# A fused attention, Mamba and mixture-of-experts kernel: the last state's read-out given to GpSimd and a DMA, small weights loaded in three groups, new order tables

**Trace summary.** The page is one execution under the profiler, slowest core; times in us unless marked ns, Lnnn a source line. Parts: engine busy times, 40 slices in busy tenths (PEclk is TensorE's granted clock), DMA queues, the critical chain, the costliest instruction groups (busy, mean ns, idle before and its releaser), DMA issues. The chain is left out here.

```text
span 1750.7 us, 24213 instructions
## 1 busy us (share of the span) xinstructions
PE 1542.9 (88%) x8688; PEld 1082.4 (62%) x8688; DVE 1396.8 (80%) x2149; ACT 1116.2 (64%) x1749; POOL 819.8 (47%) x475
## 2 busy tenths in 40 slices
...
GB/s 208 123 62 97 17 11 74 124 95 58 20 139 118 82 17 87 136 89 43 41 135 102 81 26 96 134 91 24 63 126 106 64 20 118 132 86 10 1 1 10
DMA packets 45140, 134.12 MB, mean 77 GB/s; under 512 B 5578, under 2 KB 26572, under 8 KB 44892
## 3 DMA queue, kind: packets, MB, share of 16 engines
...
## 5 line engine op out<-in xcount | busy, mean ns | idle before, releaser
L441 PE MATMUL YP<-W,HH 128*128 128x256 f16 (+1 forms) x3840 | 640.6, 320 | 40.8 <-DVE Z L1061 32.8
L441 PEld LDWEIGHTS YP<-W,HH 128*128 128x128 f16 (+1 forms) x3840 | 518.7, 138 | 142.1 <-issue 52.3
L441 PE MATMUL HP<-ZNT,W 128*128 128x384 f16 x3072 | 540.7, 329 | 20.4 <-DVE ZNT L995 8.5
L936 DVE TENSOR_TENSOR_SCAN ST<-DA,MP 128x768 f32<-128x768 f32 x256 | 447.6, 1749 | 34.5 <-DMA U<-ST 10.8
L1132 POOL TENSOR_TENSOR ST<-ST,CB 128x1536 f32<-128x1536 f32 x120 | 426.8, 3557 | 82.4 <-DVE ST L936 74.8
L1171 POOL TENSOR_TENSOR HH<-HF,HH 128x768 f16<-128x768 f32 x128 | 216.8, 1710 | 499.5 <-DVE HF L1014 499.5
L441 PEld LDWEIGHTS HP<-ZNT,W 128*128 128x128 f16 x3072 | 296.9, 98 | 241.1 <-ACT HH L735 17.5
L709 ACT ACTIVATE DA<-DEL,CHAN 128x383 f32<-128x383 f32 x512 | 269.2, 602 | 32.6 <-DVE ST L936 31.8
L923 DVE TENSOR_TENSOR MP<-DU,MP 128x768 f32<-128x768 f32 x256 | 245.2, 958 | 43.1 <-PE MP L441 30.7
L735 ACT ACTIVATE HH<-HP,UNSCALE 128x384 f32<-128x384 f32 x256 | 143.4, 578 | 189.7 <-PE HP L441 167.8
L1061 DVE SCALAR_TENSOR_TENSOR Z<-YP,COMB,Z 128x256 f32<-128x256 f32 x384 | 175.1, 474 | 99.5 <-PE YP L441 98.3
...
## 6 DMA issues: line engine op xcount, KB each, us to landing
U<-ST POOLq DMA_DIRECT2D x105, 768.0 KB, 6.0
CB<-rows_c SPq DMA_DIRECT2D x128, 192.0 KB, 3.1
...
```

The lines of the kernel that those rows point to most:

```text
L441: return nc.tensor.matmul(out_, lhsT, rhs, start=(k == 0), stop=(k == n - 1))
L936: v.tensor_tensor_scan(wide(ST[:, s % RING, own, :]), wide(DA[:, n % DAS, own, :]), DB, 0.0, ALU.mult, ALU.add).then_inc(scanned, 1)
```

**Old kernel.**

- time, median of 3 runs: 1753.84 us (1750.72 to 1758.47)
- time of the profiled execution, and its span: 1752.59 us, 1750.7 us
- TensorE matmul busy: 1542.9 us (88%)
- VectorE busy: 1396.8 us (80%)
- ScalarE busy: 1116.2 us (64%)
- GpSimd busy: 819.8 us (47%)
- mean granted TensorE clock, as a share of full speed: 0.941
- accumulating DMA `sum`: issues, KB each: 105, 768

**Task.**

```python
# h: [8, 384, 256] = attention-free token mixing of x (256 rows) next to txt (128 rows)
h = h + mamba(layernorm(h)) ; h = h + ffn(layernorm(h))

def mamba(x):                        # D_IN 512, D_STATE 16, T 384
    x_in, z = split(x @ W_in)
    xc = silu(causal_conv4(x_in) + conv_b)
    dt, Bm, Cm = split(xc @ W_x)
    delta = softplus(dt @ W_dt + b_dt)
    for t in range(T):               # h: [512, 16]
        h = h * exp(delta[t][:, None] * A) + (delta[t] * xc[t])[:, None] * Bm[t]
        y[t] = sum_s h[:, s] * Cm[t, s] + xc[t] * D
    return layernorm(x + (y * silu(z)) @ W_out)

def ffn(z):                          # 2 loops over 8 experts, D 256, F 512
    for _ in range(2):
        zn = rmsnorm(z); comb = routing_weights(zn)
        z = z + sum_e comb[:, e] * (silu(zn @ w1[e].T) @ w2[e].T)
    return z
```

**Modification.** The last state goes the way of the other fifteen: GpSimd multiplies it by C, and it is added up by TensorE (item 0) or by a DMA (items 1 to 7). VectorE's `finish` only multiplies the total by the gate. The counts in the waits follow. The small weights are loaded in three groups with a semaphore each, item 0's text is loaded behind the first group, and each consumer waits for its own group. The order tables of all engines are replaced.

```diff
     "DVE": """   (START, its head)
-        mask tok_kv.0 w1_max.0 tok_kv.1 tok_kv.2 tok_kv.3 w1_max.1 w1_max.2 tok_y.0 tok_y.1 w1_max.3 tok_stats
-        tok_norm w1_max.4 tok_x2 w1_max.5 conv.0 w1_max.6 conv.1 w1_max.7 conv.2 conv.3 w2_max.0 w1_top bc xb.0
+        mask tok_kv.0 tok_kv.1 tok_kv.2 tok_kv.3 pick tok_y.0 tok_y.1 w1_max.0 w1_max.1 w1_max.2 tok_stats
+        tok_norm w1_max.3 tok_x2 w1_max.4 w1_max.5 w1_max.6 w1_max.7 conv.0 conv.1 conv.2 conv.3 w2_max.0
...
     "SP": """   (START, its head)
-        w1_load.0 w2_plain.1 w1_load.1 w2_plain.3 w1_load.2 w1_load.3 w1_load.4 txt_load w1_load.5 w1_load.6
-        w2_plain.5 w2_load.0 w1_load.7 w2_load.2 c_rows x_load+ w2_plain.7 w2_load.4 w2_load.6 c_load.0
+        w1_load.0 w1_load.1 w1_load.2 w2_plain.1 w2_plain.3 w2_plain.5 w2_plain.7 txt_load+ w1_load.3 w1_load.4
+        w1_load.5 x_load+ w1_load.6 w1_load.7 w2_load.0 w2_load.2 w2_load.4 w2_load.6 w1_again.0 w1_again.1
...
     "DVE": """   (PERIOD, around finish)
-        scan.15.1- conv.0 conv.1 finish.0- finish.1- add.12.1-- conv.2 add.12.2-- h_scale.14.0-- out_stats.0-
+        add.12.1-- scan.15.1- conv.0 conv.1 conv.2 conv.3 finish.0- finish.1- h_scale.14.0-- h_scale.14.1--
...
     "POOL": """   (PERIOD, around the last state)
-        c_times.13- sum.13- low_h.12.0-- low_h.12.1-- c_times.14- sum.14- low_h.14.0-- low_h.14.1-- pow3- pow4-
+        low_h.12.0-- low_h.12.1-- c_times.14- sum.14- c_times.15- sum.15- low_h.14.0-- low_h.14.1-- pow3- pow4-
...
-        LATER = [(IDENT[:, :], ident), (OW[:, :, :], out_w), (WRES[:, :, :], w_res), (ROW[:, :, :], rows),
-                 (WIN[:, :, :], w_in), (CHAN[:, :, :], chan), (WX[:, :, :], w_x), (WDT[:, :], w_dt),
-                 (PICKF[:, :], pick), (WRF[:, :, :], w_route), (NW[:, :], norm_w), (WOUT[:, :, :], w_out),
-                 (LOWER[:, :], lower)]
+        LATER = [[(IDENT[:, :], ident), (OW[:, :, :], out_w), (WRES[:, :, :], w_res), (ROW[:, :, :], rows)],
+                 [(WIN[:, :, :], w_in), (CHAN[:, :, :], chan), (WX[:, :, :], w_x), (WDT[:, :], w_dt), (PICKF[:, :], pick)],
+                 [(WRF[:, :, :], w_route), (NW[:, :], norm_w), (WOUT[:, :, :], w_out), (LOWER[:, :], lower)]]
...
-            for dst, src in LATER:
-                sp.dma_start(dst, src).then_inc(weights_in, 16)
+            for group, loaded in zip(LATER, weights_in):
+                for dst, src in group:
+                    sp.dma_start(dst, src).then_inc(loaded, 16)
+                if loaded is weights_in[0]:
+                    sp.dma_start(H1[:, 0, LB, :], txt[0]).then_inc(txt_in[0], 16)
...
                 elif stage == "c_load":
                     n = S * i + k[0]
                     sp.wait_ge(c_out, 16 * (i + 1))
-                    if k[0] == 1 and i:
-                        sp.wait_ge(y_gated, 2 * i)
-                    elif n >= CBS:
-                        sp.wait_ge(hc_made, (S - 1) * i + max(k[0] - 1, 0))
+                    if n >= CBS:
+                        sp.wait_ge(hc_made, n - CBS + 1)
...
                     for m in range(M):
-                        mm = matmul(Y_SUM[m], IDENT[:, :], ST[:, (n - 1) % RING, m, :] if n else Y[:, m, :], n, S)
+                        mm = matmul(Y_SUM[m], IDENT[:, :], ST[:, (n - 1) % RING, m, :] if n else Y[:, m, :], n, S + 1)
                     mm.then_inc(y_in_psum, 1)
...
                 elif stage == "tap":
...
                     if i == 1:
                         act.wait_ge(y_in_psum, S - 1)
                     elif i:
-                        act.wait_ge(y_summed, 16 * ((S - 1) * (i - 1) - 1))
+                        act.wait_ge(y_summed, 16 * (S * (i - 1) - 2))
...
                 elif stage == "finish":
                     half, = k
-                    n = S * i + S - 1
                     own = slice(HM * half, HM * (half + 1))
-                    last = ST[:, (S - 1) % RING, own, :]
-                    dve.wait_ge(scanned, 2 * n + half + 1)
-                    dve.wait_ge(c_in[n % CBS], 16 * (n // CBS + 1))
-                    link(v.tensor_tensor(last, last, CB[:, n % CBS, :].unsqueeze(1).to_broadcast([P, HM, T]), ALU.mult))
                     if i:
-                        dve.wait_ge(y_summed, 16 * (S - 1) * i)
+                        dve.wait_ge(y_summed, 16 * S * i)
                         total = Y[:, own, :]
                     else:
-                        dve.wait_ge(y_in_psum, S)
+                        dve.wait_ge(y_in_psum, S + 1)
                         total = HALF_SUM[half]
-                    link(v.tensor_tensor(last, last, total, ALU.add))
                     dve.wait_ge(sz_made, M * (i + 1))
-                    v.tensor_tensor(SZ[:, own, :], last, SZ[:, own, :], ALU.mult).then_inc(y_gated, 1)
+                    v.tensor_tensor(SZ[:, own, :], total, SZ[:, own, :], ALU.mult).then_inc(y_gated, 1)
...
                 elif stage == "sum":
                     s, = k
-                    pool.wait_ge(hc_made, (S - 1) * i + s + 1)
+                    pool.wait_ge(hc_made, S * i + s + 1)
                     if s:
-                        pool.wait_ge(y_summed, 16 * ((S - 1) * (i - 1) + s))
+                        pool.wait_ge(y_summed, 16 * (S * (i - 1) + s))
```

More of the change, by code:

```diff
@@ L53 @@
     "SP": """
-        w1_load.0 w2_plain.1 w1_load.1 w2_plain.3 w1_load.2 w1_load.3 w1_load.4 txt_load w1_load.5 w1_load.6
-        w2_plain.5 w2_load.0 w1_load.7 w2_load.2 c_rows x_load+ w2_plain.7 w2_load.4 w2_load.6 c_load.0
[L56 to L59, removed]
+        w1_load.0 w1_load.1 w1_load.2 w2_plain.1 w2_plain.3 w2_plain.5 w2_plain.7 txt_load+ w1_load.3 w1_load.4
+        w1_load.5 x_load+ w1_load.6 w1_load.7 w2_load.0 w2_load.2 w2_load.4 w2_load.6 w1_again.0 w1_again.1
+        c_rows c_load.0 c_load.1 w1_again.2 w1_again.3 c_load.2 c_load.3 w1_again.4 c_load.4 w1_again.5
+        w1_again.6 c_load.5 w1_again.7 c_load.6 w2_again.0 c_load.7 w2_again.2 c_load.8 c_load.9 c_load.10
+        w2_again.4 w2_again.6 c_load.11 c_load.12 x_load++ c_load.13 c_load.14 c_load.15 c_rows+ c_load.0+
+        c_load.1+
     """,
@@ L67 @@
[L67 to L71, removed]
+        widen_x.1 widen_x.2 widen_x.3 dbc delta.0 delta.1 delta.2 delta.3 widen_z.0 cast.0 widen_z.1 widen_z.2
@@ new lines @@
+        cast.1 cast.2 y_add.0 y_add.1 cast.3 y_add.2 cast.4 y_add.3 cast.5 widen_z.3 y_add.4 cast.6 project.0+
+        y_add.5 cast.7 y_add.6 project.1+ cast.8 project.2+ y_add.7 project.3+ cast.9 y_add.8 mix.0+ y_add.9
+        cast.10 mix.1+ y_add.10 turn_mixed+ cast.11 mix_out+ y_add.11 cast.12 y_add.12 cast.13 turn_x2.0+
+        turn_x2.1+ y_add.13 cast.14 y_add.14 cast.15 y_add.15 widen_x.0+ widen_x.1+ y_add.16 widen_x.2+
+        widen_x.3+ mamba_out.0 mamba_out.1 mamba_out.2 dbc+ delta.0+ delta.1+ delta.2+ turn_z.0.0 turn_z.0.1
@@ L77 @@
[L77 to L81, removed]
@@ L82 @@
-        decay.3+ silu.3.3 sz.2+ silu.4.0 silu.4.1 hi.4.0 silu.4.2 silu.4.3 hi.4.1
+        tok_exp.0 tok_exp.1 tok_exp.2 ew_exp tok_exp.3 a_prep ytt x2t.0 x2t.1 tap.0 tap.1 tap.2 u.0 tap.3 u.1
+        u.2 u.3 dt abs.0 abs.1 abs.2 abs.3 ex sz.0 ln sz.1 decay.0 y_init w1_split.0 decay.1 w1_split.1 decay.2
+        decay.3 w1_split.2 w1_split.3 decay.4 w1_split.4 decay.5 sz.2 w1_split.5 sz.3 w1_split.6 decay.6
+        tok_exp.0+ decay.7 w1_split.7 w2_split.0 tok_exp.1+ decay.8 tok_exp.2+ w2_split.2 decay.9 tok_exp.3+
@@ L83 @@
+        decay.10 decay.11 w2_split.4 w2_split.6 ytt+ decay.12 decay.13 decay.14 x2t.0+ x2t.1+ decay.15 tap.0+
+        tap.1+ tap.2+ u.0+ tap.3+ u.1+ u.2+ u.3+ dt+ abs.0+ abs.1+ abs.2+ abs.3+ high.0 ex+ lg_exp.0 silu.0.0
+        silu.0.1 ln+ hi.0.0 silu.0.2 silu.0.3 hi.0.1 silu.1.0 silu.1.1 y_init+ silu.1.2 silu.1.3 silu.2.0
+        silu.2.1 decay.0+ hi.2.0 silu.2.2 silu.2.3 hi.2.1
     """,
     "DVE": """
-        mask tok_kv.0 w1_max.0 tok_kv.1 tok_kv.2 tok_kv.3 w1_max.1 w1_max.2 tok_y.0 tok_y.1 w1_max.3 tok_stats
@@ L96 @@
-        weigh.0 db.0.1+ add.0.0 add.0.1 add.0.2 scan.0.1+ db.1.0+ add.1.0 scan.1.0+ db.1.1+ scan.1.1+
-        h_scale.2.0 db.2.0+ add.1.1 scan.2.0+ h_scale.2.1 add.1.2 db.2.1+ scan.2.1+ db.3.0+ add.2.0 scan.3.0+
-        db.3.1+ h_scale.4.0 add.2.1 scan.3.1+
+        mask tok_kv.0 tok_kv.1 tok_kv.2 tok_kv.3 pick tok_y.0 tok_y.1 w1_max.0 w1_max.1 w1_max.2 tok_stats
+        tok_norm w1_max.3 tok_x2 w1_max.4 w1_max.5 w1_max.6 w1_max.7 conv.0 conv.1 conv.2 conv.3 w2_max.0
+        w2_max.2 w2_max.4 w1_top bc xb.0 xb.1 xb.2 xb.3 w2_max.6 ope del w1_scale w2_top db.0.0 scan.0.0 db.0.1
@@ new lines @@
+        w2_scale scan.0.1 db.1.0 scan.1.0 db.1.1 scan.1.1 db.2.0 scan.2.0 db.2.1 scan.2.1 db.3.0 scan.3.0 db.3.1
+        scan.3.1 db.4.0 scan.4.0 db.4.1 scan.4.1 db.5.0 scan.5.0 db.5.1 scan.5.1 db.6.0 scan.6.0 db.6.1 scan.6.1
+        tok_kv.0+ db.7.0 scan.7.0 db.7.1 tok_kv.1+ scan.7.1 db.8.0 tok_kv.2+ scan.8.0 db.8.1 scan.8.1 tok_kv.3+
+        db.9.0 scan.9.0 db.9.1 scan.9.1 tok_y.0+ db.10.0 scan.10.0 tok_y.1+ db.10.1 scan.10.1 db.11.0 scan.11.0
```

(101 more changed lines are left out.)

47 lines of the change are left out of this document (13 added, 34 removed).

**Effect.** The edit saved 2.4% of the run time.

| | before | after |
|---|---|---|
| time, median | 1753.24 us (1750.72 to 1758.47) | 1711.66 us (1709.76 to 1716.67) |
| span of the profiled execution | 1750.7 us | 1709.6 us |
| TensorE, VectorE, ScalarE, GpSimd busy, us | 1542.9, 1396.8, 1116.2, 819.8 | 1531.2, 1369.0, 1097.9, 855.6 |
| mean granted TensorE clock | 0.941 | 0.953 |

The ratio of the times is 0.9763, 95% interval 0.9741 to 0.9785: 41.6 us faster, where 1743 us was forecast and 1724 us was the lower end of the range.

The account below looks back on a forecast made before the run. The prediction took TensorE to bound the steady stretch (busy 187.4 of 200 us). Its terms: 1753.8 - 7 (repeating items) - 6 (start) + 2 (last item), about 1743 us, range 1724 to 1765 us.

Parts of the forecast that it names:

- Six us at the start: Start of the kernel: mixing ahead of every weight maximum and grouped waits save up to 8 us, of which 6 us kept.
- A quarter of VectorE's freed 3.8 us an item, 7 us in all: Seven overlapped items: VectorE loses 3.8 us of work each, a quarter credited, about 1 us an item, 7 us less.
- The longer read-out may be handed on through the fixed orders, 1768 us: Seven items: each gate 4 us later, passed to TensorE, 28 us lost against 13 gained, 1768 us; slower had chance 0.17.
- the rival: Strongest way to slower: in each of seven items the gate's 4 us delay reaches TensorE, 28 us; slower had chance 0.17.
- Four us later in the last item, 2 us of them at the end: Last item, last scan to first projection: 11.5 us instead of 7.7, 4 us later, perhaps 2 us reaching the end.

**Why the prediction was right on the direction and wrong on the size.**

**The main cause.** The change made the kernel 41.6 us faster (1753.2 to 1711.7 us, ratio 0.976). About 27 us of that come from the new order of the start: with item 0's part of the new tables alone, the old read-out and the small weights in one group, the kernel took 1728.3 us against 1755.3 us for the kernel before beside it, and VectorE's waits in the first item's scans fell from 24.9 to 5.3 us. By the ratios (0.984 against 0.976) that leaves about 13 us. Some 9 of them come with the rest of the new order, that of the repeating tables above all, and not with the read-out: with VectorE still reading out the last state, but ahead of two of the four convolutions, and all else new, the kernel took 1715.8 us (ratio 0.979, 0.976 to 0.981). In the traces it went from the first output projection of item 0 to that of item 7 in 1339.0 us, against 1357.0 us with the new start alone. The last 4 us lie inside the intervals, so the new read-out by itself is not shown to gain or to lose anything in the new order.

**"Six us at the start" is the step that failed.** The forecast saw one wait at the start, the first weight maximum that held the mixing until 18.6 us, and credited 6 us. That wait was real: with the new order the mixing started at 10.7 us, and the token statistics behind it came 8.6 us earlier. But the stretch from 85.4 us on, the first item's scans, was never costed: its gain stood in the sum as nothing. There VectorE did 98.5 us of work in 128.7 us and waited 24.9 us for TensorE, which the list of waits of that stretch showed beforehand. The new order cut these waits to 4 us and the stretch to 108.9 us, 19.8 us less. With 12.9 us from ahead of the first scan, the first projection came 33 us earlier, where 6 were forecast. The lead was still there at the end: 41 us.

**Why the scans of the first item had waited.** For the longest of the waits, 8.7 of the 24.9 us, the trace shows a chain of three lists: GpSimd idled 6.3 and 7.4 us around one partition reduction of 0.4 us placed between two products; TensorE waited 9.8 us for the later product; and the broadcast that VectorE needed stood behind that sum in TensorE's list, so that VectorE idled 8.7 us. Putting the two reductions side by side removed one pause and brought the first projection 8.2 us forward in the trace, but the median was 1751.4 us against 1755.3 us for the kernel before beside it, and the interval of the ratio (0.996 to 1.000) includes no change. With the key-value products and the mixing output put ahead of every weight maximum as well, it was 1745.5 us, 9 us faster, and 21.6 us of waits were left in the scans. So no single move makes the 27 us; which of the many moves of the new tables are needed with each other was not settled.

**"A quarter of VectorE's freed 3.8 us an item, 7 us in all": the number was near by luck, the reason wrong.** The seven repeating items gained 8.4 us. But VectorE's amount of work was not what TensorE waited for. With VectorE's old read-out in the new tables the kernel took 1738.6 us when it stood behind four convolutions, and 1715.8 us when it stood behind two: 19 us (by the ratios) to 23 us (by the medians) from the place alone, with the same 3.8 us of work. In the first case TensorE waited 3.3 to 4.1 us for the gate in every item, in the second in none of the six middle ones.

**"The longer read-out may be handed on through the fixed orders, 1768 us": a kernel in this direction exists, but the trace doesn't show the route.** With the new read-out alone in the old tables the kernel took 1782.1 us, 27 us slower than the kernel before beside it. GpSimd's product of 3.5 us and the DMA of 6 us had only two convolutions to run under, and VectorE waited 5.4 to 5.8 us for the DMA in each of six items and 9.6 us in the last, more than the 3.8 us it was spared. But not every item passed this on, as the rival had it. From the first projection of item 0 to that of item 3 the kernel lost nothing (584.6 us against 585.4 us before). It lost 3.1 us ahead of item 0's projection, 16.6 us from item 3 to item 6 and 9.0 us in the last period, and 12 of these 28 us are three stretches with the same instructions at a granted 0.90 in place of 1.00. Such stretches also stood in two kernels with VectorE's read-out, so how much of the 27 us the read-out itself costs in the old order stays open.

The new tables put all four convolutions (7.5 us) between the last scan and the gate, and the wait is 0.6 to 2.2 us in the six middle items. In the second item it is 0.65 us:

```profile
374.14 3.44 POOL L1129 TENSOR_TENSOR ST<-ST,CB 128x1536 f32<-128x1536 f32 x1 [1.47 <-DVE ST L939]
374.92 3.74 DVE L865 SCALAR_TENSOR_TENSOR ST<-MP,CHAN,ST 128x383 f32<-128x383 f32 x6 [0.87 <-ACT ST L663]
...
379.44 3.74 DVE L865 SCALAR_TENSOR_TENSOR ST<-MP,CHAN,ST 128x383 f32<-128x383 f32 x6 [0.78 <-ACT ST L663]
383.84 1.83 DVE L951 TENSOR_TENSOR SZ<-U,SZ 128x768 f32<-128x768 f32 x2 [0.65 <-DMA U<-ST]
```

The forecast gave slower a chance of 17 in 100. It could have been lower by counting: the diff shows four convolutions ahead of the gate, 7.5 us, against 9.6 us of the read-out, so that most of it is covered.

**"Four us later in the last item, 2 us of them at the end": right on the 4 us.** From the end of the last scan to the projection went 7.6 us before and 11.5 us after, as no next item's convolutions are left to hide it, and TensorE's wait for that gate grew from 2.6 to 5.4 us. The 2 us that were to reach the end are not seen: from the first projection of item 6 to that of item 7 the kernel took 184.4 us, 1.4 us less than before. With VectorE's read-out ahead of two convolutions and all else new it was 183.7 us.

**The three groups of small weights.** They were not undone by themselves. With the new order of the start, one group and three groups reached the first scan at the same 74.2 us (the two kernels at 1728.3 and 1715.8 us; in the whole change, with the same order up to there, it was 72.5 us), so nothing of the gain can be seen to come from them.
